# Weight casts of the first attention moved to ScalarE, low parts to GpSimd

### What does this kernel compute?

```python
# x (32,128,160), context (32,128,256); 20 heads of 64
n = layer_norm(x, ln1);  x = x + attention(n, n, a1)          # first attention: self
n = layer_norm(x, ln2);  x = x + attention(n, context, a2)    # second: cross
x = geglu_ff(layer_norm(x, ln3)) + x
x = cross_attention_text_and_ip(x, context) + x               # 20 heads of 8
# attention: q = x@wq, k = ctx@wk, v = ctx@wv (160|256 x 1280)
# softmax(q k^T / 8) v, then @ wo (1280x160) + bo
```

### What was edited?

ScalarE copies the normalised input after two chunk casts and not after four. Of the chunks from 10 on, VectorE keeps the casts of 10 and 11 (in its first step) and of 30 to 33 (behind its last pair); ScalarE casts 12 to 29, four behind the first double step and then two ahead of the first turned copy and two behind the second of each double step. The low parts of 14 and 15 go to GpSimd, behind pair 2. In the second attention the maximum of pair 3, head 0 stands behind the copy `t_copy(1, 1)`.

```diff
-DVE_LOWS = range(14, 16)
-FIRST_SPLIT = 10
-CHUNKS_A_STEP = 2
-LOWS_BEHIND = {1: range(10, 14), 3: range(16, 18), ...}
+DVE_SPLITS = {0: (10, 11), 10: range(30, 34)}
+ACT_SPLITS = {0: (12, 13), 2: (16, 17), 4: (20, 21), 6: (24, 25), 8: (28, 29)}
+ACT_LATE = {0: (14, 15), 2: (18, 19), 4: (22, 23), 6: (26, 27)}
+LOWS_BEHIND = {1: range(10, 14), 2: range(14, 16), 3: range(16, 18), ...}
@@ scalar
-            for i in range(4):
+            for i in range(2):
                 high(i)
             act.wait_ge(pool_const, 4)
             norm_halves(0)
-            for i in range(4, 8):
+            for i in range(2, 8):
                 high(i)
@@ scalar, double steps
                     if (a, p) == (0, 0):
                         context_high()
+                    elif a == 0:
+                        for i in ACT_SPLITS[p]:
+                            high(i)
                     t_copy(a, p)
...
                     t_copy(a, p + 1)
+                    if (a, p) == (0, 0):
+                        for i in ACT_SPLITS[0]:
+                            high(i)
+                    if a == 0:
+                        for i in ACT_LATE.get(p, ()):
+                            high(i)
@@ vector
                         t_copy(1, 0)
                         for hh in range(2):
                             maximum(1, 2, hh)
-                        maximum(1, 3, 0)
                         t_copy(1, 1)
-                        maximum(1, 3, 1)
+                        for hh in range(2):
+                            maximum(1, 3, hh)
                         continue
...
                     if a == 0:
-                        split_chunks()
+                        for i in DVE_SPLITS.get(p, ()):
+                            high(i)
...
-                    if (a, p) == (0, 2):
-                        for i in DVE_LOWS:
-                            low(i)
                     t_copy(a, p)
-                    if a == 0 and p >= 2:
-                        split_chunks()
...
-                    if (a, p) == (0, 0):
-                        split_chunks()
                     t_copy(a, p + 1)
...
                 if a == 0:
-                    for _ in range(2):
-                        split_chunks()
+                    for i in DVE_SPLITS[PAIRS]:
+                        high(i)
```

More of the change, by code:

```diff
@@ L11 @@
-import itertools
 from contextlib import ExitStack
@@ L98 @@
 DVE_EARLY = 2
-DVE_LOWS = range(14, 16)
 POOL_FIRST = 10
-FIRST_SPLIT = 10
-CHUNKS_A_STEP = 2
-LOWS_BEHIND = {1: range(10, 14), 3: range(16, 18), 5: range(18, 22), 7: range(22, 26), 9: range(26, 30), 11: range(30, 34)}
+DVE_SPLITS = {0: (10, 11), 10: range(30, 34)}
+ACT_SPLITS = {0: (12, 13), 2: (16, 17), 4: (20, 21), 6: (24, 25), 8: (28, 29)}
+ACT_LATE = {0: (14, 15), 2: (18, 19), 4: (22, 23), 6: (26, 27)}
+LOWS_BEHIND = {1: range(10, 14), 2: range(14, 16), 3: range(16, 18), 5: range(18, 22), 7: range(22, 26), 9: range(26, 30), 11: range(30, 34)}
 HT = T // 2
@@ L1313, in _ @@
                 k_copy(0, p)
[L1314 to L1318, removed]
             def context_low():
```

### What did one profiled run look like?

How to read it: one execution, slowest core, us unless ns; L and a number is a source line. 1 busy time by engine, 2 the same in 40 slices (tenths; PEclk the granted TensorE clock), 3 DMA queues, 4 the chain that set the end, 5 groups by cost and what they waited for, 6 DMA issues and landing times.

```text
span 242.0 us, 5409 instructions; the slowest of 8 cores (238.5 to 242.0 us)
## 1 busy us (share of the span) xinstructions
PE 226.1 (93%) x1990; PEld 191.9 (79%) x1990; DVE 158.0 (65%) x319; ACT 135.4 (56%) x467; POOL 132.5 (55%) x146
## 2 busy tenths in 40 slices
PE   5799989799989999999899999999999998899993
PEld 4477878788878978878789988888878895678882
DVE  3728798788898978644627446363573239988813
ACT  2548646292655622568936547283453456897750
POOL 1375596338789794106971924142835999923110
PEclk9999999999999999999999999999999999999999
DMA  4897748600823303000010000000000000000000
GB/s 97 206 251 192 218 115 246 197 24 3 239 52 100 93 0 91 32 3 0 4 41 3 0 3 0 0 4 0 21 0 0 3 0 0 3 0 14 5 16 27
DMA packets 11002, 13.93 MB, mean 58 GB/s; under 512 B 993, under 2 KB 7778, under 8 KB 10978
## 3 DMA queue, kind: packets, MB, share of 16 engines
q1 hardware_dynamic: 10832, 13.53, 20.8%
q10 hardware_dynamic: 146, 0.07, 0.1%
HBM read 13.27 MB, written 0.33 MB: 56 GB/s over the span
## 4 chain that ended last, share of the span: by engine, by line
PE 75%; DVE 13%; ACT 3%; DMA 3%; issue 3%; POOL 1%; SPq 0%; DVEq 0%; POOLq 0%; ACTq 0%
PE pAB L720 21%; PE pS L720 13%; PE pY L720 13%; PE pO L720 10%; PE pT_ L720 7%; PE pT_ L850 3%; PE pO L850 2%; DMA staging<-in_q_rest 2%; DVE k_hi L1210 2%; DVE nmx L1272 2%; PE pT_ L1103 2%; PE pY L1103 1%; DMA xc<-in_x 1%; ACT prob L541 1%; DVE kT L1267 1%
## 5 line engine op out<-in xcount | busy, mean ns | idle before, releaser
L400 POOL TENSOR_TENSOR prob<-prob,rden 128x512 f32<-128x512 f32 x40 | 41.6, 1052 | 55.0 <-DVE rden L1280 54.5
L541 ACT ACTIVATE prob<-pAB,nmx 128x128 f32<-128x128 f32 x80 | 28.1, 378 | 13.9 <-DVE nmx L1272 13.9
L541 ACT ACTIVATE prob<-pS,nmx 128x128 f32<-128x128 f32 x80 | 28.5, 426 | 0.0
L541 ACT ACTIVATION_READ_ACCUMULATOR prob<-pS,nmx 128x1 f32 x80 | 21.4, 268 | 0.0
L1272 DVE TENSOR_REDUCE nmx<-pAB 128x4 f32<-128x512 f32 x20 | 12.8, 683 | 7.6 <-PE pAB L720 7.6
L541 ACT ACTIVATION_READ_ACCUMULATOR prob<-pAB,nmx 128x1 f32 x80 | 17.4, 217 | 0.0
L532 ACT ACTIVATE pT<-pO 128x512 f32<-128x512 f32 x10 | 6.0, 603 | 19.5 <-PE pO L850 19.5
L1267 DVE COPY kT<-pAB 128x512 f32<-128x512 f32 x10 | 6.9, 686 | 11.8 <-PE pAB L720 11.8
L681 ACT ACTIVATE prob<-prob 128x1024 f32<-128x1024 f32 x10 | 10.6, 1061 | 6.7 <-DVE prob L1442 6.7
L1272 DVE TENSOR_REDUCE nmx<-pS 128x4 f32<-128x512 f32 x20 | 13.4, 672 | 0.0
L720 PE MATMUL pT_<-pT,V 128*64 128x128 f32 x160 | 10.9, 279 | 2.2 <-DVE vz L1285 2.2
(11 more groups left out here) (307 smaller groups left out, 695.8 us busy)
## 6 DMA issues: line engine op xcount, KB each, us to landing
staging<-in_k SPq DMA_DIRECT2D x5, 320.0 KB, 5.1
staging<-in_v SPq DMA_DIRECT2D x4, 320.0 KB, 3.1
staging<-in_q SPq DMA_DIRECT2D x3, 320.0 KB, 6.2
strA<-in_wo SPq DMA_DIRECT2D x1, 800.0 KB, 8.9
strB<-in_wo SPq DMA_DIRECT2D x1, 800.0 KB, 6.8
staging<-in_q_rest SPq DMA_DIRECT2D x3, 240.0 KB, 5.7
row<-in_rows SPq DMA_DIRECT2D x1, 640.0 KB, 9.9
staging<-in_w SPq DMA_DIRECT2D x2, 320.0 KB, 2.8
```

Source lines behind the costliest of these rows:

```text
L400: pool.tensor_tensor(v, v, rden[:, u % 2, hh, :].unsqueeze(2).broadcast_to([P, B, N]), ALU.mult).then_inc(norm_done, 1)
L541: last = nc.scalar.activation(prob[:, u % 2, hh, b * N:(b + 1) * N], duo[u % 2][hh][:, b * N:(b + 1) * N], ACT.Exp, bias=nmx[:, u % 2, hh, ...
```

### How long did it take before?

| | |
|---|---|
| time, median of 3 | 243.45 us (243.43 to 243.81) |
| the profiled execution | 243.97 us, span 242.0 us (cores 238.5 to 242.0) |
| busy share | PE 93%, DVE 65%, ACT 56%, POOL 55% |
| busy in 30 to 40 us | PE 8.98, DVE 9.58, ACT 6.69, POOL 7.82 of 10 us |
| busy in 40 to 50 us | PE 8.71, DVE 7.30, ACT 3.43, POOL 3.68 of 10 us |
| busy in 60 to 70 us | PE 9.51, DVE 9.23, ACT 6.77, POOL 7.73 of 10 us |
| low part on GpSimd, 128x640 and 32x640 | 1.67 and 1.53 us |
| low part on VectorE, 128x640 and 32x640 (chunks 14, 15) | 0.79 and 1.55 us |

### Faster or slower?

Run time went down by 1.5%.

The changed kernel took 239.86 us (median of 4 runs, 239.51 to 240.11) against 243.44 us for the kernel before in the same rounds. The ratio is 0.9849, with a 95% interval of 0.983 to 0.9867. The profiled execution took 239.51 us; the spans of its cores go from 233.6 to 237.7 us.

What follows compares the result with a forecast made beforehand. TensorE was taken to bound the kernel; gains of 0.5 + 1.0 + 0.9 + 0.5 + 0.7 + 0.6 = 4.2 us, less 0.5 for GpSimd, took 243.45 to 239.8 us, range 238.2 to 241.8.

Steps and rivals of the forecast that it cites:

- The low parts: First attention, before 43.60: making the low parts of chunks 14 and 15 on GpSimd gains 0.9 of 1.29 us.
- The moved maximum: Second attention, at 117.07: moving the maximum of pair 3, head 0 frees 0.6 of a 0.90 us gap.
- The start: First product: n_hi no longer stands behind the two query casts, which gains 0.5 us.
- The 1.32 us wait: TensorE's gap at the first product, with n_hi behind two query casts; 0.5 us of it expected as gain.
- The gaps behind casts: First attention: TensorE's gaps for VectorE's pT copy (1.00 us), kT (0.49) and V (0.72), queued behind casts, go.
- ScalarE's price: Four 640-column casts take about 2.7 us within 2.93 us idle before pair 2's exponentials; later pairs take two, about 1.3 us.
- The 0.5 us taken off for GpSimd's later normalisation: First attention: 0.5 us subtracted from the gains because GpSimd's normalisation of pair 3 ends just when its transposes want it.

### Why the time was forecast right, and which steps were not

**The main cause.** In the first attention TensorE stood still for short copies of VectorE that were queued behind weight casts, and for one low part that VectorE made late. Each engine's timeline here keeps the program's order, so a short copy waits for all that stands ahead of it. With the casts put back on VectorE and all else kept, the kernel took 242.89 us instead of 239.86, and gaps of 1.00, 0.51, 0.72 and 0.29 us came back, each with a VectorE copy as its releaser; the stretch from the first scores to the end (the span without its first 14 to 18 us, which differ by core; 224.54 us before, 219.77 us with the change) grew by 3.14 us. With the low parts of chunks 14 and 15 back alone it grew by 1.52 us. The moved maximum is worth 0.19 us. Together 4.85 us, against 4.77 us for all at once.

**For most of it the place in the queue decides, and not the load.** In the kernel before, with only some casts moved behind the copies on the same engine, 1.46 us were gained behind the first scores and the time was 241.84 us. Three of the four gaps behind casts went that way, though part of the win came back as waits of 0.40 and 0.29 us elsewhere; the fourth, 0.72 us for a copy of V, was not tested by itself, and VectorE's load may have a part in it. The two low parts were late on VectorE even when it had only the casts of two chunks left in the first attention's steps, since they stand behind copies of V that wait for TensorE's own products.

**The prediction of the total held by cancellation, which is luck.** It said 239.8 us; 239.86 was measured. It summed 4.2 us of gains and took off 0.5. What the runs show is 4.8 us of gain behind the first scores and about a microsecond of loss ahead of them.

**The start: wrong sign.** The prediction gave 0.5 us of gain to the input copies that ScalarE now makes ahead of the query casts. With this reordering alone the kernel took 244.64 us against 243.45, and the changed kernel without it took 238.52 against 239.86. Two things failed. The 1.32 us wait was read on one core, where the query weights landed late (the cast of q_rest stood idle for 1.28 us until its DMA came). Of the other seven only one shows a wait for n_hi (0.78 us), and on three of them ScalarE itself stood idle for TensorE's transposes ahead of that copy (1.57, 0.40 and 1.14 us). And the second pass of the first product needs q_hi, the cast query weights: on six of eight cores it started 0.56 us behind the first pass before, and on six of eight 1.00 us with the copies in front. That the second pass would wait was seen and set against a gain which most cores did not have. In the profiles the rest of the loss lies in how many of the 16 passes of this product run at the slow pitch, of which more below.

**The gaps behind casts: right mechanism, too small.** The prediction priced three at 1.0 + 0.5 + 0.7 = 2.2 us by the idle time beside the matmul and left out a fourth of 0.28 us. They measured 3.14 us. The idle time in the row is counted from the end of the matmul before, and the ends overlap the next start: sixteen score matmuls take 1.16 us, but in an unbroken stream the next group starts 0.99 us behind them. So a gap can cost more than the row says. On core 0, with the casts back on VectorE, the step with the 1.01 us gap is 1.08 us longer than in the changed kernel, the one with 0.50 and 0.72 us is 1.67 longer, and the one with 0.28 us is 0.39 longer: 3.14 us for 2.51 us in the rows. The mean of 0.16 us a gap is close to the 1.16 - 0.99 = 0.17 us of the overlap; for a single gap the overlap is no rule.

**The low parts: right mechanism, 1.5 us and not 0.9.** The prediction took the end of the two GpSimd low parts as the new limit and put the end of pair 2's normalisation, behind which they stand, some 2 us ahead of the start of VectorE's low parts. That reading was short. In the kernel before (slowest core) it ended at 38.13 us, 2.96 us ahead of 41.09:

```profile
35.98 2.15 POOL L400 TENSOR_TENSOR prob<-prob,rden 128x512 f32<-128x512 f32 x2 [0.24 <-DVE rden L1280]
...
41.09 0.79 DVE L1204 TENSOR_TENSOR q_lo<-staging,q_hi 128x640 fp32r<-128x640 f32 x1
```

Less the 0.9 us by which GpSimd is slower, that is 2.1 us, more than the gap of 1.29 us. GpSimd's timeline on the slowest core of the changed kernel:

```profile
38.11 1.57 POOL L372 TENSOR_TENSOR q_lo<-staging,q_hi 128x640 fp32r<-128x640 f32 x1
39.83 1.54 POOL L372 TENSOR_TENSOR q_rest<-staging,q_rest 32x640 fp32r<-32x640 f32 x1
41.44 2.04 POOL L399 TENSOR_TENSOR prob<-prob,rden 128x512 f32<-128x512 f32 x2
```

They ended at 41.37 us, the query product of that step started at 41.53 with no wait, and so the whole gap went: 1.29 us in the row, 1.52 us in the stretch behind the first scores.

**ScalarE's price: right.** It was put at 2.7 us for the first four casts, inside 2.93 us of idle time, and they took 2.5 us. Behind the first scores no matmul of the first attention waits for ScalarE; weight loads, which overlap the matmuls, wait for it at one to three places a core, 0.2 to 0.4 us each. The 0.5 us taken off for GpSimd's later normalisation did not exist either: TensorE waits for no normalisation in the first attention.

**The moved maximum: 0.6 us forecast, 0.2 us measured.** In the second attention a maximum of pair 3 went behind a copy that TensorE waits for. The copy did come earlier, and the wait fell from 0.90 to 0.35 us. But the second transposes of pair 2, one stage later, then wait for GpSimd (0.15 us on the slowest core, and the overlap lost with it): its normalisation stands behind four low parts and starts 9.07 us after the scores of pair 2 in both orders. The prediction priced the place that was helped and not the next one, where another engine sets the time.

### What carries over to other kernels?

When an engine is busy 60% of the time and the bottleneck still waits for it, look at what stands ahead of the awaited instruction in its queue: bulk work goes behind the short copies, or better to an engine that idles just there. Price a change at the start of a kernel from all cores, not from the slowest, since arrival times differ there, and cut the spans at a fixed instruction to see 0.1 us. Ask of every operation that is put ahead of another who waits for the one that was put back, and of every gap that closes which engine sets the time of the next stage.

### What did the runs show of the hardware?

**A VectorE cast stretches beside GpSimd, a ScalarE cast does not.** Casts of float32 to fp32r, 128x640 but for two smaller ones of ScalarE; VectorE's in the kernel before, then ScalarE's in the changed one (nanoseconds: least, median, most):

```profile
L1210 DVE CAST k_hi<-staging x5: 481/1116/1826, 30.1 to 59.2; 128x640 fp32r<-128x640 f32 x5
```

```profile
L505 ACT ACTIVATE k_hi<-staging x7: 417/728/839, 6.7 to 53.0; 128x640 fp32r<-128x640 f32 x5, 128x256 fp32r<-128x256 f32 x1, 128x384 fp32r<-128x384 f32 x1
```

VectorE alone is the faster engine for this cast, 0.48 us; while GpSimd makes low parts it needed up to 1.83 us. The Trainium skill, page "SBUF — State Buffer", section "SBUF: two separate sides", says that VectorE, in some of its operations, and GpSimd share a port pair that one instruction locks for its whole length while the other is blocked, and that ScalarE never waits there. The trace agrees: ScalarE's casts of 640 columns stay between 0.72 and 0.84 us (the 417 ns are of a 256-column cast). That the stretching made the kT gap (two casts in 3.38 us, just ahead of the copy) is read from the trace, and no run separated it from the place in the queue.

**The first product runs at two speeds.** Its passes of 512 columns start 0.43 us apart at first and 0.235 us apart later, and when that switches differs by core. In the kernel before it never ran slow on two cores. On core 4 of the changed kernel the granted clock of 12 to 14 us is 0.50, the lower level of 1.2 GHz; the row of that window, and the passes of that core's timeline:

```profile
12.00:14.00 2.00, 2.00 (x6) 1.58 (x5) 0.00 (x0) 1.44 (x4) 1.78 (x3) 0.50 0.71 147
```

```profile
12.34 0.63 PE L728 MATMUL pS<-n_hi,q_hi 128*128 128x512 f32 x1
12.77 0.63 PE L728 MATMUL pAB<-n_hi,k_lo 128*128 128x512 f32 x1
...
17.01 0.40 PE L728 MATMUL pS<-n_rest,k_rest 96*128 96x512 f32 x1
17.25 0.39 PE L728 MATMUL pS<-n_rest,q_rest 96*128 96x512 f32 x1
```

On the slowest core the same pitch of 0.43 us stands beside a granted clock of 1.00, so here the pitch tells more than the record. The Trainium skill, page "TensorE: Matmul & The Clock Gate", section "Seeing it yourself", warns that on trn2 the trace events of the clock have been seen to be unreliable; by that warning too, the pitch is the better witness. Of the 16 passes (slow: shown with more than 0.55 us), 4.9 ran slow before (mean of 8 cores), 6.0 in the changed kernel with the old start, 7.9 in the changed kernel and 10.9 with the early copies alone. In four of the five profiles of kernels with the early copies the mean is 7.4 to 10.9, in the fifth 4.5; in the three without them it is 4.9 to 6.5. So the 0.4 us of the later second pass is shown, and whether and why the slow stretch lasts longer with the early copies stays open.
